# A down stage and its norm in another order, and x0 plus bias made by accumulating transfers

## The chip, the cores and the metric

The kernel runs on all 8 cores of one Trainium2 chip, four on each of its two dies. Each core does its share alone; nothing is sent between cores. The time is device microseconds (us) of the slowest core, median over several executions. The profile is of one execution and shows its slowest core, core 4, unless a core is named.

## The reference, cut to what matters

Four blocks, each followed by a layer norm over 256 features, batch 4, 256 positions:

```
x1   = left * right @ out_W + out_b + x
x1n  = rmsnorm(x1, norm2_w)
mlp  = gelu(x1n @ up1_W + up1_b) * (x1n @ up2_W + up2_b) @ down_W + down_b
x    = layernorm(x + (mlp + x1))          # x2 of the kernel
up   = x @ ternary(W_up).T ; gate = x @ ternary(W_gate).T
x    = layernorm(x + (silu(up) * gate) @ ternary(W_down).T)
...                                       # retention, its norm, a linear layer and the last norm
```

`ternary(w)` is clip(round(w / scale), -1, 1) * scale with scale = mean(|w|). The sum that the first norm sees is mlp + x1 + x, so the input x (here x0) enters twice: once inside x1, once beside it with down_b.

## The kernel before

Each core holds 256 positions of one batch element as two halves of 128 (PAST and OWN) and gives back 128. Weights come in on SP's one queue, all issued in the first 11 us in a fixed order. Each engine runs a list written out by hand; semaphores join them. TensorE fills PSUM banks; a name such as `up1_0` is one filling. `FILLS` (L58) is the order of the fillings; `homes()` deals seven banks out to them in turn, and a filling must wait until the bank's filling before it is drained. `down0` and `down1` take no new bank: they go on in those of `out0` and `out1`, which hold x1 already. `held.clear()` after `down1` gives those two banks back to the turn.

The first feed-forward computes in two parts (hi and lo) to keep float32 precision. Its up stage makes `up1_j` and `up2_j` for j = 0, 1, 2, first j = 0 and 1 together, then 2. ScalarE does `gelu(j)` and `hid_hi`, VectorE `up_product(j)` and `hid_lo`. The down stage (`hidden_product`) adds for each half h eighteen products: hi and lo of pieces 0 and 1, four products with the low weights, then piece 2. Then comes the norm: VectorE's `moments` (bn_stats, bn_aggr), POOL's `power` (variance to the power -1/2), VectorE's `layer_norm`, TensorE's transposes `x2T0` and `x2T1`, ScalarE's `x_hi` and VectorE's `x_lo`. Between these stand the steps that make the ternary weights of the second feed-forward: `absum` on ScalarE, `scale_sum` on TensorE (filling `absum0` to `absum2`), `scale_of` and `ternary_round` on VectorE, `ternary_sign` on ScalarE. After them ScalarE starts the Silu of the second feed-forward (L765).

x0 plus down_b, named `x0b` (in the trace `x_and_bias`), is one POOL instruction, and two products with the identity (`ident`) add it to the `down` banks after the up stage. POOL also sums eight factor matrices by accumulating transfers (`add_factor`, L1172 and L1175), each waiting for the one before. `warm_up` (L341) are products on ones whose result nobody reads.

Of the kernel before, what the change touches and what calls it, by code (L numbers as in the profile page):

```python
# [14 lines left out]
B, S, D = 4, 256, 256  # L15
P = 128
# [28 lines left out]
WIDE_ROWS = {name: n for n, name in enumerate(("norm2_w", "down_b", "gn_w", "gn_b", "f_b"))}  # L45
# [12 lines left out]
FILLS += ["absum0", "up1_0", "up2_0", "up1_1", "up2_1", "absum1", "up1_2", "up2_2", "down0", "absum2", "down1", "x2T0", "x2T1"]  # L58
# [43 lines left out]
def build(nc, x_dram, row_dram, wide_dram, early_dram, table_dram, w_dram, out_dram):  # L102
# [4 lines left out]
    with ctx:  # L107
# [29 lines left out]
        wide_rows = sb("wide_rows", [P, len(WIDE_ROWS), D])  # L137
# [92 lines left out]
        x0b_ready = sem("x0b_ready")  # L230
# [53 lines left out]
        @block.sync  # L284
        def _(e):
            def load(dst, name):
                at, cols = WEIGHTS[name]
                e.dma_start(dst, w_dram[:, at:at + cols]).then_inc(loaded[name], 16)

            for h in range(NH):  # L290
                e.dma_start(x0[:, h], x_dram[:, h]).then_inc(x_loaded[h], 16)  # L291
            load(w_right[:, :, :], "right")
            load(w_left[:, :, :], "left")
            load(w_gates[:, :, :, :], "gates")
            for k in range(NC):
                load(w_up_raw[:, k, :], f"up{k}")
            load(w_out[:, :, :], "out")
            e.dma_start(rows[:, :], row_dram).then_inc(rows_loaded, 16)
            e.dma_start(wide_rows[:, :, :], wide_dram).then_inc(wide_loaded, 16)
            load(raw_ffn["ffn_up"][:, :, :], "ffn_up")  # L300
            load(raw_ffn["ffn_gate"][:, :, :], "ffn_gate")
            load(w_down_raw[:, :, :], "down")
            load(w_qkvg[:, :, :], "qkvg")
            load(raw_ffn["ffn_down"][:, :, :], "ffn_down")
            e.dma_start(tables[:, :], table_dram).then_inc(tables_loaded, 16)
            load(w_o[:, :, :], "o")

            e.wait_ge(out_ready, 1)
            e.dma_start(out_dram, x5[:, :]).then_inc(out_stored, 16)
            e.wait_ge(out_stored, 16)  # L310

        @block.tensor
        def _(pe):
# [108 lines left out]
            scale_sum(0)  # L422
# [11 lines left out]
            for group in (range(FJ - 1), range(FJ - 1, FJ)):  # L434
                keys = []
                for j in group:
                    for n, name in enumerate(("up1", "up2")):
                        keys.append((j, n, open_bank(f"{name}_{j}")))
                        both_passes(keys[-1][-1], up_part(w_up_h, j, n), xh, start=True)
                if 0 in group:  # L440
                    wait_drained(pe, "x1T1")
                for j, n, out in keys:
                    both_passes(out, up_part(w_up_h, j, n), xl)
                for j, n, out in keys:
                    if j == 0:
                        lo_weights_ready(n)
                    both_passes(out, up_part(w_up_l, j, n), xh, stop=True).then_inc(filled, 1)
                if 0 in group:
                    scale_sum(1)

            def hidden_product(name, order, pieces, done, weights, lo_weights=None):
# [37 lines left out]
                else:  # L489

                    for h in order:
                        for j in range(pieces - 1):
                            piece(j, (h,))
                        lo_products(h)
                        piece(pieces - 1, (h,)).then_inc(filled, 1)
                        if h == first:
                            scale_sum(2)


            pe.wait_ge(x0b_ready, 1)  # L500
            for h in range(NH):
                add(open_bank(f"down{h}")[:, 0:D], ident, x0b[:, h])
            hidden_product("down", (PAST, OWN), FJ, 0, w_down_h, w_down_l)

            warm_up(WARM["x2"])
            for h in range(NH):
# [135 lines left out]
        def _(e):  # L642
# [103 lines left out]
            A(w_down_h[:, :, :], w_down_raw[:, :, :], ACT.Copy).then_inc(down_hi, 1)  # L746
            gelu(0)
            gelu(1)
            hid_hi("up2_0", 0)
            absum(4, 2, 0)  # L750
            gelu(2)
            hid_hi("up2_1", 1)
            absum(5, 2, 1)
            hid_hi("up2_2", 2)
            ternary_sign(0, 0)
            A(scratch[:, 2:3], eps_ln[:, :], ACT.Silu)
            ternary_sign(1, 0)
            x_hi("x2T0", 0)
            ternary_sign(0, 1)
            x_hi("x2T1", 1)  # L760
# [75 lines left out]
        def _(e):  # L836
# [183 lines left out]
            down_weights_lo(0)  # L1020
            up_product(0)
            down_weights_lo(1)
            hid_lo(0, 0)
            up_product(1)
            scale_of(1)
            hid_lo(1, 1)
            up_product(2)
            ternary_round(0, 1)
            hid_lo(2, 2)
            ternary_round(1, 0)  # L1030
            moments("down0", "x2_0")
            scale_of(2)
            drains(layer_norm(x2[:, PAST], "down0", "x2_0"), "down0")
            moments("down1", "x2_1")
            x_lo("x2T0", PAST, NH + 1)
            drains(layer_norm(x2[:, OWN], "down1", "x2_1"), "down1")
            x_lo("x2T1", OWN, NH + 2)
# [99 lines left out]
        def _(e):  # L1137
# [73 lines left out]
            for h in range(NH):  # L1211
# [126 lines left out]
```

## Time and profile before

| | |
|---|---|
| median of 3 runs | 89.25 us (88.92 to 89.49) |
| the profiled execution | 89.09 us |
| its span on core 4, the slowest | 87.2 us |
| spans of the 8 cores | 85.1 to 87.2 us |
| busy share PE, DVE, ACT, POOL | 85%, 65%, 61%, 31% |
| HBM read | 12.08 MB, DMA engines nearly full to 35 us |

The execution's time is 1.9 us more than the span, for what lies before its first and after its last instruction. A busy share is an average over stages; which engine the others wait for is read from the chain of waits, stage by stage.

### The profile page before, as it was taken

The page shows a single profiled execution, that of the slowest core. Times are in us where ns is not written, and L with a number is a line of the kernel's source. Part 1 is how long each engine was busy: PE and PEld are TensorE (multiplying, and loading weights), DVE is VectorE, ACT ScalarE, POOL GpSimd, SP SyncE. Part 2 cuts the span into 40 slices and gives each one's busy share as a digit, 9 for nine tenths or more (in the row PEclk, how much of TensorE's full clock was granted, in tenths as well). Part 3 has the DMA queues.
Part 4 walks back from the last instruction along what each step waited for, and adds up shares of the span by engine and source line. Part 5 has one row for each costly group of instructions (what it writes and reads, how often), then busy time and mean ns, then how long its engine had stood idle before and what let it go on. Part 6 is the DMA issues. An engine that isn't in the chain of part 4 may idle for free.

```text
span 87.2 us, 1373 instructions; the slowest of 8 cores (85.1 to 87.2 us)
## 1 busy us (share of the span) xinstructions
PE 73.7 (85%) x466; PEld 60.7 (70%) x466; DVE 57.0 (65%) x128; ACT 53.3 (61%) x110; POOL 27.0 (31%) x53
## 2 busy tenths in 40 slices
PE   4955996999996899997995999979799979999700
PEld 4725895977674799995993799958576635798500
DVE  0060759799877999959954777788557958450070
ACT  4490239899988966877956399982112794331410
POOL 6084410372039045012136030301460963300000
PEclk9998589999999999999999999999999999999998
DMA  0989999999999999913500708070008053000001
GB/s 19 173 206 288 318 319 290 353 362 346 300 326 333 342 332 311 202 19 37 91 0 0 117 3 116 5 108 12 0 8 119 0 60 64 0 0 8 0 0 60
DMA packets 3689, 12.31 MB, mean 141 GB/s; under 512 B 417, under 2 KB 930, under 8 KB 3170
## 3 DMA queue, kind: packets, MB, share of 16 engines
q1 hardware_dynamic: 2450, 10.04, 36.6%
q0 software_dynamic: 1088, 2.10, 15.5%
q10 hardware_dynamic: 144, 0.08, 0.3%
q8 instruction: 4, 0.07, 0.3%
q14 instruction: 3, 0.02, 0.1%
HBM read 12.08 MB, written 0.13 MB: 140 GB/s over the span
## 4 chain that ended last, share of the span: by engine, by line
PE 51%; DVE 16%; ACT 14%; DMA 7%; issue 6%; POOL 2%; SPq 1%; DVEq 0%; POOLq 0%
PE bank L324 42%; DMA w_right<-weights_in 7%; PE unread L341 5%; ACT hidden_hi L726 3%; ACT act_out L765 3%; PE bank L330 3%; DVE w_up_lo L935 2%; DVE conv L899 2%; DVE qz L1091 2%; ACT ffn_down_ternary L731 2%; POOL rs_power L1162 2%; DVE x_lo L976 1%; DVE hidden L1009 1%; SPq L291 1%; ACT abs_out L774 1%
## 5 line engine op out<-in xcount | busy, mean ns | idle before, releaser
L341 PE MATMUL unread<-ones 128*128 128x256 f32 x36 | 11.8, 465 | 1.1 <-POOL ones L1145 1.1
L1175 POOL DMA_DIRECT2D factors<-weights_in x7 | 6.3, 893 | 12.1 <-DMA factors<-weights_in 12.1
L341 PEld LDWEIGHTS unread<-ones 128*128 128x128 f32 x36 | 8.0, 237 | 2.3 <-POOL ones L1145 1.1
L324 PE MATMUL bank<-w_qkvg,x3T 128*128 128x256 f32 (+1 forms) x20 | 5.9, 426 | 0.6 <-ACT x3T L783 0.6
L980 DVE TENSOR_TENSOR hidden_lo<-hidden,hidden_hi 128x512 fp32r<-128x512 f32 x7 | 4.8, 686 | 1.1 <-ACT hidden_hi L726 0.9
L726 ACT ACTIVATE hidden_hi<-hidden 128x512 fp32r<-128x512 f32 x7 | 4.4, 629 | 1.1 <-DVE hidden L1009 0.7
L1162 POOL TENSOR_TENSOR rs_power<-ssq,neg_half 128x1 f32<-128x1 f32 x4 | 2.4, 606 | 7.3 <-ACT squares_out L655 7.2
L324 PE MATMUL bank<-conv,w_gates 128*128 128x128 f32 x32 | 4.0, 277 | 0.8 <-DVE conv L899 0.8
L324 PEld LDWEIGHTS bank<-w_qkvg,x3T 128*128 128x128 f32 x20 | 3.5, 190 | 1.5 <-issue 1.3
L324 PEld LDWEIGHTS bank<-conv,w_gates 128*128 128x128 f32 x32 | 3.8, 192 | 1.0 <-issue 1.0
L324 PE MATMUL bank<-x_hi,w_up_hi 128*128 128x256 f32 x24 | 3.9, 297 | 0.6 <-ACT x_hi L722 0.4
L1049 DVE SCALAR_TENSOR_TENSOR hidden<-bank,qc,act_out 128x512 f32<-128x512 f32 x4 | 3.0, 752 | 1.7 <-ACT act_out L765 1.7
L783 ACT ACTIVATE x3T<-bank 128x256 f32<-128x256 f32 x2 | 0.8, 383 | 5.4 <-PE bank L330 5.4
L1156 POOL TENSOR_SCALAR var_eps<-mv 128x1 f32<-128x1 f32 x4 | 0.9, 228 | 10.3 <-DVE mv L857 10.3
L324 PEld LDWEIGHTS bank<-x0T,w_right 128*128 128x128 f32 x16 | 2.7, 245 | 1.9 <-DMA w_right<-weights_in 1.7
L324 PE MATMUL bank<-x0T,w_right 128*128 128x128 f32 x16 | 2.9, 336 | 1.3 <-DMA w_right<-weights_in 1.3
L935 DVE TENSOR_TENSOR w_up_lo<-w_up_raw,w_up_hi 128x768 fp32r<-128x768 f32 x3 | 4.0, 1349 | 0.0
L324 PE MATMUL bank<-qz,qkT 128*128 128x512 f32 x8 | 3.9, 605 | 0.0
L324 PEld LDWEIGHTS bank<-x_hi,w_up_hi 128*128 128x128 f32 x24 | 3.1, 188 | 1.1 <-DVE x_lo L976 0.5
L737 ACT ACTIVATE act_out<-bank,early 128x256 f32<-128x256 f32 x6 | 2.5, 470 | 2.1 <-PE bank L324 2.0
L324 PE MATMUL bank<-ffn_down_ternary,hidden_lo 128*128 128x256 f32 x16 | 3.4, 295 | 0.4 <-DVE hidden_lo L980 0.4
L911 DVE RECIPROCAL w_rec<-one_tanh 128x256 f32<-128x256 f32 x2 | 3.5, 1753 | 0.1
(206 smaller groups left out, 210.4 us busy)
## 6 DMA issues: line engine op xcount, KB each, us to landing
factors<-weights_in POOLq DMA_DIRECT2D x8, 256.0 KB, 4.4
w_up_raw<-weights_in SPq DMA_DIRECT2D x2, 768.0 KB, 10.2
ffn_up_raw<-weights_in SPq DMA_DIRECT2D x1, 1024.0 KB, 15.7
ffn_gate_raw<-weights_in SPq DMA_DIRECT2D x1, 1024.0 KB, 18.3
w_qkvg<-weights_in SPq DMA_DIRECT2D x1, 1024.0 KB, 22.8
ffn_down_raw<-weights_in SPq DMA_DIRECT2D x1, 1024.0 KB, 25.2
tables<-tables_in SPq DMA_DIRECT2D x1, 838.0 KB, 27.2
w_down_raw<-weights_in SPq DMA_DIRECT2D x1, 768.0 KB, 20.1
```

The lines of the kernel that those rows point to most:

```text
L324: return mm(out, stationary, moving, start=start, stop=stop, skip_group_check=True)
L330: last = nc.tensor.transpose(out[:, c * P:(c + 1) * P], source[:, c * P:(c + 1) * P], ident)
L341: mm(unread[:, 0:S], ones[:, 0:P], ones[:, :], start=True, stop=True)
L726: A(hid_h[:, 2 * j:2 * j + 2, :], hid[:, j % 2], ACT.Copy).then_inc(hid_h_ready, 1)
L737: last = A(act_out[:, j % 2, m, :], bank(f"up1_{j}")[:, m * S:(m + 1) * S], ACT.Gelu, bias=v("up1_b", 2 * j + m))
L765: drains(A(act_out[:, j % 2], chunks(bank(f"fup_{j}")[:, :]), ACT.Silu, scale=qs[:, 0:1]), f"fup_{j}")
L911: V.reciprocal(w_rec[:, h], one_tanh[:, h]).then_inc(rec_ready, 1)
L935: TT(w_up_l[:, k, cols], w_up_raw[:, k, cols], w_up_h[:, k, cols].bitcast(fp32), ALU.subtract).then_inc(up_lo_dve, 1)
L980: TT(hid_l[:, 2 * j:2 * j + 2, :], hid[:, j % 2], hid_h[:, 2 * j:2 * j + 2, :].bitcast(fp32), ALU.subtract).then_inc(hid_l_ready, 1)
L1049: drains(STT(out=hid[:, j % 2], in0=chunks(bank(f"fgate_{j}")[:, :]), scalar=qc[:, :], in1=act_out[:, j % 2], op0=ALU.mult, op1=ALU.mult), ...
L1162: TT(rs_power[:, i:i + 1], base, neg_half[:, :], ALU.pow).then_inc(powers_ready, 1)
L1175: e.dma_start(factors[:, :], w_dram[:, at:at + 2 * D], accum_op=ALU.add).then_inc(loaded["factors"], 16)
```

## The change

Five things are changed.

1. `x0b` is no longer computed on POOL. SP loads x0 into it a second time (two transfers, 128 KB each), and POOL adds down_b by two accumulating transfers from HBM, issued ahead of `power("x1_0")`. `wide_rows` loses the down_b column block.
2. TensorE adds `x0b` to each half right behind that half's transpose `x1T`, ahead of the up stage; `scale_sum(0)` moves behind the first sixteen up products.
3. The down stage does pieces 0 and 1 of both halves, the low weights of both, then piece 2 of each. `scale_sum(2)` moves behind `warm_up` of x2, and `absum2` behind `down1` in FILLS.
4. VectorE and ScalarE lists between the up stage and the second feed-forward are reordered: both moments, both norms, both x_lo, then the last rounds.
5. The transfer of `ffn_down` goes ahead of that of `qkvg`.

```
-FILLS += ["absum0", "up1_0", "up2_0", "up1_1", "up2_1", "absum1", "up1_2", "up2_2", "down0", "absum2", "down1", "x2T0", "x2T1"]
+FILLS += ["absum0", "up1_0", "up2_0", "up1_1", "up2_1", "absum1", "up1_2", "up2_2", "down0", "down1", "absum2", "x2T0", "x2T1"]
...
@@ SP
-            e.dma_start(wide_rows[:, :, :], wide_dram).then_inc(wide_loaded, 16)
+            e.dma_start(wide_rows[:, :, :], wide_dram[:, 0:WIDE_KEPT * D]).then_inc(wide_loaded, 16)
+            for h in range(NH):
+                e.dma_start(x0b[:, h], x_dram[:, h]).then_inc(x0_again, 16)
...
+            load(raw_ffn["ffn_down"][:, :, :], "ffn_down")
             load(w_qkvg[:, :, :], "qkvg")
-            load(raw_ffn["ffn_down"][:, :, :], "ffn_down")
...
@@ TensorE
                 turn(f"x1T{h}", x1n[:, h])
-            scale_sum(0)
+                pe.wait_ge(x0b_ready, 16 * NH)
+                add(open_bank(f"down{h}")[:, 0:D], ident, x0b[:, h])
...
                 if 0 in group:
+                    scale_sum(0)
                     wait_drained(pe, "x1T1")
...
                     for h in order:
                         for j in range(pieces - 1):
                             piece(j, (h,))
+                    for h in order:
                         lo_products(h)
+                    for h in order:
                         piece(pieces - 1, (h,)).then_inc(filled, 1)
-                        if h == first:
-                            scale_sum(2)
-
-
-            pe.wait_ge(x0b_ready, 1)
-            for h in range(NH):
-                add(open_bank(f"down{h}")[:, 0:D], ident, x0b[:, h])
+
             hidden_product("down", (PAST, OWN), FJ, 0, w_down_h, w_down_l)
 
             warm_up(WARM["x2"])
+            scale_sum(2)
...
@@ ScalarE
+            absum(4, 2, 0)
             gelu(0)
             gelu(1)
             hid_hi("up2_0", 0)
-            absum(4, 2, 0)
+            hid_hi("up2_1", 1)
             gelu(2)
-            hid_hi("up2_1", 1)
+            hid_hi("up2_2", 2)
             absum(5, 2, 1)
-            hid_hi("up2_2", 2)
+            A(scratch[:, 2:3], eps_ln[:, :], ACT.Silu)
             ternary_sign(0, 0)
-            A(scratch[:, 2:3], eps_ln[:, :], ACT.Silu)
+            x_hi("x2T0", 0)
             ternary_sign(1, 0)
-            x_hi("x2T0", 0)
+            x_hi("x2T1", 1)
             ternary_sign(0, 1)
-            x_hi("x2T1", 1)
             ternary_sign(1, 1)
...
@@ POOL
+            e.wait_ge(x0_again, 16 * NH)
+            at = WIDE_ROWS["down_b"]
+            for h in range(NH):
+                e.dma_start(x0b[:, h], wide_dram[:, at * D:(at + 1) * D], accum_op=ALU.add).then_inc(x0b_ready, 16)
             power("x1_0")
             power("x1_1")
...
-            e.wait_ge(up_lo_dve, 3)
-            e.wait_ge(wide_loaded, 16)
-            plus(x0b[:, :, :], x0[:, :, :], wide_rows[:, WIDE_ROWS["down_b"], :][:, None, :].to_broadcast([P, NH, D]))\
-                .then_inc(x0b_ready, 1)
```

TensorE around the transposes of x1n, before; `x_and_bias` is x0b, `absums` feed `scale_sum`, `unread` are warm-up products:

```order
L341 MATMUL unread<-ones 128x256 x3
L330 MATMUL bank<-early,x1n 128x128 x4
L415 MATMUL bank<-absums,ones 128x2
L324 MATMUL bank<-x_hi,w_up_hi 128x256 x16
L324 MATMUL bank<-x_lo,w_up_hi 128x256 x16
```

The same place of the changed kernel:

```order
L344 MATMUL unread<-ones 128x256 x3
L333 MATMUL bank<-early,x1n 128x128 x2
L327 MATMUL bank<-x_and_bias,early 128x256
L333 MATMUL bank<-early,x1n 128x128 x2
L327 MATMUL bank<-x_and_bias,early 128x256
L327 MATMUL bank<-x_hi,w_up_hi 128x256 x16
L418 MATMUL bank<-absums,ones 128x2
L327 MATMUL bank<-x_lo,w_up_hi 128x256 x16
```

The two x0b products have moved ahead of all up products; the first of them stands between the two transposes and waits for both accumulating transfers.

TensorE from the warm-up of x2 to the second feed-forward, before (drained5 is the bank of an older filling, drained2 and drained3 are the banks of `down0` and `down1`):

```order
L341 MATMUL unread<-ones 128x256 x3
L330 MATMUL bank<-early,x 128x128 [waits drained5,drained2]
L330 MATMUL bank<-early,x 128x128
L324 MATMUL bank<-x,early 128x256 [waits drained0]
L330 MATMUL bank<-early,x 128x128 [waits drained6,drained3]
L330 MATMUL bank<-early,x 128x128
L324 MATMUL bank<-x,early 128x256 [waits drained1]
```

The same place of the changed kernel:

```order
L344 MATMUL unread<-ones 128x256 x3
L418 MATMUL bank<-absums,ones 128x2 [waits drained2,absums_ready]
L333 MATMUL bank<-early,x 128x128 [waits drained3,drained2]
L333 MATMUL bank<-early,x 128x128
L327 MATMUL bank<-x,early 128x256 [waits drained5]
L333 MATMUL bank<-early,x 128x128 [waits drained4,drained3]
L333 MATMUL bank<-early,x 128x128
L327 MATMUL bank<-x,early 128x256 [waits drained6]
```

With `absum2` dealt out after `down1`, it takes the bank of `down0` and the first transpose, `x2T0`, takes that of `down1`: the transpose of the first half now waits until both halves are normed.

VectorE from the first norm to the second feed-forward, before (L855 and L857 are the moments, L867 the norm, L976 x_lo, L987 a round):

```order
L867 TENSOR_SCALAR x<-bank,mv,rs_power 128x256
L855 BN_STATS stats<-bank 128x6
L857 BN_AGGR mv<-stats 128x2
L976 TENSOR_TENSOR x_lo<-bank,x_hi 128x2x128
L867 TENSOR_SCALAR x<-bank,mv,rs_power 128x256
L976 TENSOR_TENSOR x_lo<-bank,x_hi 128x2x128
L987 TENSOR_SCALAR ffn_gate_raw<-ffn_gate_raw,q_inv 128x2x512
L987 TENSOR_SCALAR ffn_down_raw<-ffn_down_raw,q_inv 128x1024 x2
```

The same place of the changed kernel:

```order
L869 TENSOR_SCALAR x<-bank,mv,rs_power 128x256 x2
L978 TENSOR_TENSOR x_lo<-bank,x_hi 128x2x128 x2
L989 TENSOR_SCALAR ffn_up_raw<-ffn_up_raw,q_inv 128x2x512
L968 TENSOR_REDUCE qs<-bank 128x1
L970 TENSOR_SCALAR qs<-qs 128x1
L972 RECIPROCAL q_inv<-qs 128x1
L974 TENSOR_TENSOR qc<-qs 128x1
L989 TENSOR_SCALAR ffn_gate_raw<-ffn_gate_raw,q_inv 128x2x512
L989 TENSOR_SCALAR ffn_down_raw<-ffn_down_raw,q_inv 128x1024 x2
```

Both norms now stand together ahead of both x_lo; one round and the four small instructions of `scale_of(2)` have moved behind the last x_lo, in front of the round that `ternary_sign(1, 1)` waits for.

## Rows read from the trace of the kernel before

**Rows 1.** The page, chain that ended last: shares by line

```profile
PE bank L324 42%; DMA w_right<-weights_in 7%; PE unread L341 5%; ACT hidden_hi L726 3%; ACT act_out L765 3%; PE bank L330 3%; DVE w_up_lo L935 2%; DVE conv L899 2%; DVE qz L1091 2%; ACT ffn_down_ternary L731 2%; POOL rs_power L1162 2%; DVE x_lo L976 1%; DVE hidden L1009 1%; SPq L291 1%; ACT abs_out L774 1%
```

**Rows 2.** The chain in order of time: start us, us, what

```profile
34.71 0.12 PE bank L415 x2
...
42.51 2.25 PE bank L324 x18
...
48.55 0.42 DVE x_lo L976
48.97 0.68 DVE ffn_gate_raw L987
```

**Rows 3.** TensorE's timeline: start us, us, engine line op, [idle before <-releaser]

```profile
27.33 0.44 PE L330 MATMUL bank<-early,x1n 128*128 128x128 f32 x2 [0.38 <-DVE x1n L939]
...
28.25 1.21 PE L324 MATMUL bank<-x_hi,w_up_hi 128*128 128x256 f32 x8 [0.36 <-ACT x_hi L722]
...
30.79 2.04 PE L324 MATMUL bank<-x_lo,w_up_hi 128*128 128x256 f32 x16
32.67 2.04 PE L324 MATMUL bank<-x_hi,w_up_lo 128*128 128x256 f32 x16
...
37.85 1.03 PE L324 MATMUL bank<-x_and_bias,early 128*128 128x256 f32 x4
38.52 0.59 PE L324 MATMUL bank<-w_down_hi,hidden_hi 128*128 128x256 f32 x2
```

**Rows 4.** POOL's timeline, core 4, same columns

```profile
10.32 0.80 POOL L1172 DMA_DIRECT2D factors<-weights_in  x1
...
20.08 0.40 POOL L1216 TENSOR_SCALAR decay<-w_rec 128x256 f32<-128x256 f32 x1 [0.24 <-DVE w_rec L911]
...
24.81 0.75 POOL L1162 TENSOR_TENSOR rs_power<-ssq,neg_half 128x1 f32<-128x1 f32 x1 [4.33 <-ACT squares_out L655]
```

**Rows 5.** Time to landing of the first factor transfer, L1172, core 4

```profile
DMA to landing us min/median/max: 9.4/9.4/9.4
```

**Rows 6.** The same of the seven accumulating ones, L1175, core 4

```profile
DMA to landing us min/median/max: 4.1/4.4/5.5
```

**Rows 7.** POOL's timeline on core 7: two accumulating transfers

```profile
30.75 0.93 POOL L1175 DMA_DIRECT2D factors<-weights_in  x1
38.67 0.86 POOL L1175 DMA_DIRECT2D factors<-weights_in  x1 [6.99 <-DMA factors<-weights_in]
```

**Rows 8.** Stretches, core 4: us, busy of PE, PEld, DVE, ACT, POOL, PEclk, DMA, GB/s

```profile
4.60:8.00 3.40, 1.50 (x9) 0.93 (x9) 1.40 (x5) 1.98 (x6) 2.51 (x11) 1.00 0.95 247
8.00:11.40 3.40, 3.40 (x15) 3.04 (x14) 2.08 (x8) 0.62 (x2) 1.21 (x3) 0.50 0.98 310
...
24.00:26.00 2.00, 1.90 (x9) 1.51 (x9) 1.46 (x3) 1.75 (x6) 0.75 (x1) 1.00 1.03 333
```

**Rows 9.** VectorE's timeline around the norm

```profile
43.00 0.13 DVE L966 TENSOR_REDUCE qs<-bank 128x1 f32<-128x2 f32 x1
...
43.43 0.14 DVE L972 TENSOR_TENSOR qc<-qs 128x1 f32<-128x1 f32 x1
44.11 0.55 DVE L867 TENSOR_SCALAR x<-bank,mv,rs_power 128x256 f32<-128x256 f32 x1 [0.54 <-POOL rs_power L1162]
...
45.26 0.18 DVE L857 BATCH_NORM_AGGREGATE mv<-stats 128x2 f32<-128x6 f32 x1
...
47.07 0.54 DVE L867 TENSOR_SCALAR x<-bank,mv,rs_power 128x256 f32<-128x256 f32 x1
```

**Rows 10.** ScalarE's timeline: gelu(0) and gelu(1), then up to the first Silu

```profile
33.34 1.77 ACT L737 ACTIVATE act_out<-bank,early 128x256 f32<-128x256 f32 x4 [1.48 <-PE bank L324]
...
46.59 1.14 ACT L731 ACTIVATE ffn_up_ternary<-ffn_up_raw,neg_magic 128x1024 fp32r<-128x1024 f32 x1
...
48.13 0.38 ACT L722 ACTIVATE x_hi<-bank 128x256 fp32r<-128x256 f32 x1 [0.41 <-PE bank L330]
...
50.73 0.67 ACT L765 ACTIVATE act_out<-bank,qs 128x512 f32<-128x512 f32 x1
```

More of the change, by code:

```diff
@@ L44 @@
 ROWS = {name: n for n, name in enumerate(("out_b",))}
-WIDE_ROWS = {name: n for n, name in enumerate(("norm2_w", "down_b", "gn_w", "gn_b", "f_b"))}
+WIDE_ROWS = {name: n for n, name in enumerate(("norm2_w", "gn_w", "gn_b", "f_b", "down_b"))}
+WIDE_KEPT = 4
 WEIGHTS, N_WEIGHTS = spread((
@@ L136, in build @@
         rows = sb("rows", [1, len(ROWS) * D])
-        wide_rows = sb("wide_rows", [P, len(WIDE_ROWS), D])
+        wide_rows = sb("wide_rows", [P, WIDE_KEPT, D])
         eps_ln, neg_half, neg_magic = sb("eps_ln", [P, 1]), sb("neg_half", [P, 1]), sb("neg_magic", [P, 1])
@@ L228, in build @@
         down_hi, down_lo = sem("down_hi"), sem("down_lo")
-        x0b_ready = sem("x0b_ready")
+        x0_again, x0b_ready = sem("x0_again"), sem("x0b_ready")
         absums_ready, scale_step, scales_ready = sem("absums_ready"), sem("scale_step"), sem("scales_ready")
@@ L1020, in _ @@
             down_weights_lo(0)
+            down_weights_lo(1)
             up_product(0)
-            down_weights_lo(1)
+            up_product(1)
             hid_lo(0, 0)
-            up_product(1)
-            scale_of(1)
             hid_lo(1, 1)
             up_product(2)
-            ternary_round(0, 1)
+            scale_of(1)
             hid_lo(2, 2)
@@ L1031, in _ @@
             moments("down0", "x2_0")
-            scale_of(2)
[L1033 to L1037, printed above, removed]
+            moments("down1", "x2_1")
+            drains(layer_norm(x2[:, PAST], "down0", "x2_0"), "down0")
+            drains(layer_norm(x2[:, OWN], "down1", "x2_1"), "down1")
+            x_lo("x2T0", PAST, NH + 1)
+            x_lo("x2T1", OWN, NH + 2)
+            ternary_round(0, 1)
+            scale_of(2)
             ternary_round(1, 1)
@@ L1309 @@
     wide_rows = np.concatenate([wide(a[f"L{n}"]) for n in (
-        "0_attn_norm2_w", "0_attn_down_b", "1_attn_gn_weight", "1_attn_gn_bias", "1_ffn_bias")], axis=1)
+        "0_attn_norm2_w", "1_attn_gn_weight", "1_attn_gn_bias", "1_ffn_bias", "0_attn_down_b")], axis=1)
     ups = np.concatenate([a["L0_attn_up1_W"], a["L0_attn_up2_W"]], axis=1)
```

## The prediction, made before the changed kernel ran

> **What bounds the kernel now.** I read the chain of waits first, for which lines to follow. TensorE's products carry most of it [rows 1]. In order of time [rows 2] it runs without a gap on TensorE from 29.74 us through the up stage, comes to the second half's eighteen down products (42.51, 2.25 us long, 0.125 each), and after them leaves TensorE: VectorE's x_lo at 48.55, a round at 48.97, then ScalarE's first Silu at 50.73 [rows 10]. So the up and down stages are bound by TensorE, and the start of the second feed-forward by VectorE and ScalarE in turn. From that Silu on ScalarE is full, and what follows keeps its length in my sum: the whole change is worth what it does to that one start, 50.73. Then I read TensorE's timeline for the place where x0b moves to [rows 3], POOL's for what comes ahead of the accumulating transfers [rows 4], and the landings of the transfers of the same kind [rows 5 to 7].
>
> **The adds of x0b.** Where they stand now, they take from 37.85 to 38.52, 0.67 us on the chain [rows 3]. In the new place the first fits the 0.38 us in which TensorE waits ahead of the second transpose, the second the 0.36 us before the first up product [rows 3]. Both are free there, if x0b has landed. `scale_sum(0)` comes out of that last gap and stands in the dense stretch: plus 0.12 [rows 2]. So without a wait the down stage starts at 37.85 + 0.12, not at 38.52.
>
> **When x0b lands.** POOL is done with its decay at 20.48 (20.08 + 0.40), and would have idled 4.33 us until the power at 24.81 [rows 4]. The two issues, 0.80 to 0.93 us each [rows 4, 7], fit: they start at 20.55 and about 21.45, and the power isn't held. The reload of x0 stands ahead of the big weights on SP's queue and should be there by then. TensorE waits for both transfers at about 26.95 (27.33 less the 0.38 it idled [rows 3]); that leaves 5.5 us from the second issue. The page bounds this from both sides. Accumulating factor transfers took 4.1 us when the queue was empty [rows 6]. The first factor transfer, issued at 10.32 into full DMA engines, took 9.4 [rows 5], and the accumulating one of core 7, issued at 30.75 before SP's queue ran out, was in at 38.67, 7.9 us [rows 7]. At 24 to 26 us the engines are as full: 1.03 of their time, 333 GB/s [rows 8]. The loaded rows are the nearest. x0b's transfers have half the bytes of the 7.9 us one but as many rows of 128, and there are two; I take 7.2. So x0b is ready at L = 28.65; ends for the range are 25.6 (4.1) and 31 (9.4, and a little for the second behind the first).
>
> The Trainium skill (DMA: Bandwidth & Descriptors, Anatomy of one DMA) puts a transfer issued from GpSimd at about 2.0 us and its bytes at 436 GB/s, which would be 2.3 us here and no wait at all. The trace agrees with neither end of it: 4.1 us is the least for 256 KB, and 7.9 to 9.4 where the engines are full.
>
> **What a late x0b costs.** Behind the waiting add stand the second transpose, x_hi of that half and all up products. From L: 0.05 to wake and 0.33 for the add, then 0.92 from transpose to first up product (27.33 to 28.25), sixteen hi products of 1.88 (30.79 to 32.67), and 0.12 for `scale_sum(0)`; the x_lo products start at L + 3.30 [rows 2, 3]. Before, they started at 30.79. The delay is d = L - 27.5, at least 0.12, and for 28.65 it is 1.2 us. The 0.28 or so that TensorE lost between the first up products is in this already. VectorE and ScalarE get the same shift and no more: between x_hi and gelu(0) ScalarE gains `absum(4)` (about 1.1) but was idle for 1.5 there.
>
> **The down stage.** Thirty-six products of 0.125 are 4.5 us from 37.85 + d: 42.4 + d, where the second half was through at 44.76 before (42.51 + 2.25) [rows 2]. Before, TensorE waited for piece 2's hidden in the middle of it; now all of pieces 0 and 1 and the low weights cover that. The first half's bank is filled six products earlier, 41.6 + d.
>
> **The norm, and the banks.** From filled to moments through took 0.68 (44.76 to 45.44, where L857 ends), from there to the norm 1.1 (43.00 to 44.11), the norm 0.55 [rows 9]. First half: norm at 43.4 + d. POOL makes the powers one by one, so the second half's norm starts about 0.9 later, 44.3, and ends at 44.85 + d (before 47.61). Here the order of the fillings bites: `x2T0` has been dealt the bank of `down1`, so even the first transpose waits for the second norm, 44.85 + d, though its input is there at 43.95. Then as before (47.61 to x_hi at 48.13): x_hi of half 0 at 45.4 + d. ScalarE has `ternary_sign(1, 0)` next, 1.14 [rows 10], and only then x_hi of half 1, 46.7 + d; x_lo of half 1 at 47.1 + d. It was 48.55 before: 1.45 us early, less d.
>
> **The hand-over.** Before, one round (0.68) and one sign stand between this x_lo and the Silu, 2.18 in all [rows 2, 10]. Now VectorE has a round, `scale_of(2)` (43.00 to 43.57, 0.57 [rows 9]) and the round for `ternary_sign(1, 1)`: 47.1 + 0.42 + 0.68 + 0.57 + 0.68 = 49.45, and 1.1 for the sign: 50.55 + d. Against 50.73: 0.2 gained, plus d lost. What was won in the down stage is given back by the bank and by the work put behind x_lo.
>
> **The clock.** TensorE stands still from 26.95 to 28.65, with two short gaps near. On core 4, TensorE was busy 1.50 of the 3.40 us from 4.6 to 8.0, and in the next 3.40 the granted clock was 0.50 (1.2 GHz), with TensorE busy throughout; from then on it was 1.00 (2.4 GHz) [rows 8]. A fall behind the new wait would lie in the dense up stage. 3.40 us at half clock do the work of 1.70, so a fall costs 0 (it doesn't come) to 1.7. Eight cores run and the slowest counts, so I expect it on one of the slow ones, and take 1.1, since some of the slow stretch is wait.
>
> **Other edits**, at nothing. `ffn_down` ahead of `qkvg`: it takes a place that landed 2.5 to 3 us sooner, later by the 384 KB more at some 330 GB/s, about 1.2; `absum(4)` has up to 1 us of slack behind that. If the slack goes, gelu(0) is late. POOL's freed 1.3 us: the factor transfers start sooner, and power("x2_0") must not meet them; `add_factor(2)` is issued by about 38, the moments are through at 42.3. Removing POOL's instruction beside VectorE helps only VectorE, which has slack then.
>
> **Sum**, against the profiled execution's 89.09 (0.16 under the median of 89.25): 89.1 - 0.2 + 1.2 + 1.1 = 91.2.
>
> **Rivals.**
> - A, x0b in time (landing under 6 us): d = 0.12, no fall of the clock, 89.1 - 0.2 + 0.1 = 89.0. This is the case in which the skill's figure for such transfers holds. For it: half the bytes, and 4.1 us when idle. Against: both loaded rows. Chance 0.22.
> - B, the other sign: in time, and the powers of the two halves overlap so that the second norm ends with the first (0.9 sooner), so the bank costs nothing. 89.0 - 0.9 = 88.1. It decides where the landing is under 6 us and the second norm is through by 44.0. Against it: POOL's powers stand in one queue. Chance 0.12.
> - C, the wait without the fall: 90.1. Chance 0.14.
> - D, the second transfer is served only behind the first, L = 31: d = 3.5, 1.5 for the clock, 93.9. For it: two transfers of 128 rows on one queue. Chance 0.12.
> - The forecast, 91.2, or 90.3 to 92.6 by L from 28 to 29.8: 0.40.
>
> Range: 88.5 to 93.4 leaves out B and the most of D, 2 in 10. About 1% is what a measurement of this kernel can tell from no change. Faster by over 1% is B, 0.12. Within 1% (88.4 to 90.1) are A and half of C, 0.29. Slower is the rest, 0.59.
>
> **What would show it.** In the new profile: POOL's two issues at 20.5 and 21.4 and their time to landing, over 6.5 us; TensorE idle some 1.7 us ahead of the first x_and_bias product, released by a DMA, and a stretch of granted clock under 1.00 behind it on a slow core; the down products without a gap; the first x2 transpose released by the second norm; two rounds between the last x_lo and the Silu. The prediction is wrong if x0b lands by 27 us; if the x2 transpose starts ahead of the second norm; or if the Silu comes earlier, relative to the end of the down stage, than 8.2 us.

## The result, and the profile after

| | before | changed |
|---|---|---|
| median | 89.09 us (88.81 to 89.49, 4 runs) | 97.95 us (97.53 to 99.39, 4 runs) |
| the profiled execution | 89.09 us | 97.88 us |
| spans of the 8 cores | 85.1 to 87.2 us | 93.1 to 96.1 us |

The changed kernel is slower by a ratio of 1.098 [1.093, 1.1031]. The forecast was 91.2 us in a range of 88.5 to 93.4; the time lies outside. Its profile shows core 5. Some executions are in a slower state, in which one die takes over 1% longer than the other at a lower mean clock (down to 0.80) or the time is over 1.5% above the kernel's fastest: ratios leave these out, and for r6, r7, r8 and r12, where they shift the median by over 1%, the times of the others are given one by one.

The page of the changed kernel, its line of granted clocks in 40 slices and its chain by line:

```profile
PEclk9999999999996555799999999999999999999996
...
PE bank L327 33%; DMA x_and_bias<-wide_rows_in 14%; DMA x_and_bias<-x_in 14%; SPq L289 3%; ACT act_out L767 3%; PE bank L333 2%; ACT hidden_hi L728 2%; DVE qz L1093 2%; ACT ffn_down_ternary L733 1%; ACT ffn_up_ternary L733 1%; POOL rs_power L1164 1%; ACT ffn_gate_ternary L733 1%; DVE stats L857 1%; ACT abs_out L776 1%; SPq L292 1%
```

Before, TensorE's products had 42% of this list and no transfer of x0b stood in it [rows 1]. Now 28% of the chain are the two kinds of transfer that make x0b: from 6.58 to 34.30 us there is hardly any computation in it. In order of time, start and length in us:

```profile
6.58 13.07 DMA x_and_bias<-x_in
...
19.95 0.63 POOL x_and_bias L1225
20.58 13.68 DMA x_and_bias<-wide_rows_in
...
53.40 0.56 DVE x L869
...
56.27 0.42 DVE x_lo L978
56.70 0.67 DVE ffn_up_raw L989
57.39 1.15 ACT ffn_up_ternary L733
...
59.63 0.67 ACT act_out L767
```

The share of a transfer on this chain isn't what it costs: POOL stood only 0.51 us for the reload of x0 that ended at 19.65, and would otherwise have issued at 19.44. The cost is in the other one. POOL's second accumulating transfer, issued at 20.58, is in at 34.26, and the first product with x0b follows at 34.30. TensorE's timeline of the same core, with the idle time ahead of a row and what ended it:

```profile
25.55 0.38 PE L333 MATMUL bank<-early,x1n 128*128 128x128 f32 x2
34.30 1.22 PE L327 MATMUL bank<-x_and_bias,early 128*128 128x256 f32 x2 [8.37 <-DMA x_and_bias<-wide_rows_in]
...
40.10 2.14 PE L327 MATMUL bank<-x_lo,w_up_hi 128*128 128x256 f32 x16
...
47.08 0.40 PE L327 MATMUL bank<-w_down_hi,hidden_hi 128*128 128x256 f32 x2
...
54.10 0.41 PE L333 MATMUL bank<-early,x 128*128 128x128 f32 x2 [0.50 <-DVE x L869]
```

TensorE stands for 8.37 us between the two transposes, where it stood 0.38 us before [rows 3]. Then the clock: stretches of core 5 (columns as in [rows 8]):

```profile
29.63:36.45 6.82, 2.15 (x7) 1.52 (x7) 0.05 (x1) 0.46 (x2) 0.00 (x0) 0.50 1.04 304
36.45:39.87 3.42, 3.42 (x17) 3.42 (x17) 2.11 (x3) 3.33 (x5) 0.86 (x1) 0.50 0.63 242
39.87:44.00 4.13, 4.13 (x37) 4.13 (x37) 3.27 (x7) 2.34 (x6) 0.00 (x0) 1.00 0.47 65
```

TensorE, idle since 25.93, is granted 0.50 (1.2 GHz) from 29.63 to 39.87. The first part falls in the wait and costs nothing; the up products to 39.87 run at half speed. All eight cores show such a stretch, 6.8 to 10.2 us long, beginning between 28 and 32 us.

**The account.** The x_lo products started at 30.79 [rows 3] and start at 40.10, 9.31 later. From there to the Silu it took 19.94 us (50.73 less 30.79) and takes 19.53, 0.41 less. From the Silu to the end of the span it is 36.47 on both sides (87.2 - 50.73 and 96.1 - 59.63). 9.31 - 0.41 = 8.9, which is the difference of the spans.

### The profile page after: what moved, and what is told of

It reads as the page before. It is cut to its first block, busy times and chain, and to the rows that moved or that the text cites. A ratio compares the mean times of both kernels' runs of the same rounds, so it can differ in the third digit from the quotient of the medians.

```text
span 96.1 us, 1376 instructions; the slowest of 8 cores (93.1 to 96.1 us)
## 1 busy us (share of the span) xinstructions
PE 76.1 (79%) x466; PEld 62.5 (65%) x466; DVE 57.0 (59%) x128; ACT 53.5 (56%) x110; POOL 27.4 (29%) x54
## 2 busy tenths in 40 slices
DMA packets 4265, 12.70 MB, mean 132 GB/s; under 512 B 481, under 2 KB 1506, under 8 KB 3746
## 3 DMA queue, kind: packets, MB, share of 16 engines
q0 software_dynamic: 1376, 2.36, 16.2%
## 4 chain that ended last, share of the span: by engine, by line
PE 36%; DMA 28%; ACT 12%; DVE 8%; SPq 6%; issue 5%; POOL 3%; DVEq 0%; POOLq 0%
PE bank L327 33%; DMA x_and_bias<-wide_rows_in 14%; DMA x_and_bias<-x_in 14%; SPq L289 3%; ACT act_out L767 3%; PE bank L333 2%; ACT hidden_hi L728 2%; DVE qz L1093 2%; ACT ffn_down_ternary L733 1%; ACT ffn_up_ternary L733 1%; POOL rs_power L1164 1%; ACT ffn_gate_ternary L733 1%; DVE stats L857 1%; ACT abs_out L776 1%; SPq L292 1%
## 5 line engine op out<-in xcount | busy, mean ns | idle before, releaser
L327 PE MATMUL bank<-x_and_bias,early 128*128 128x256 f32 x4 | 2.3, 671 | 8.4 <-DMA x_and_bias<-wide_rows_in 8.4
L724 ACT ACTIVATE x_hi<-bank 128x256 fp32r<-128x256 f32 x4 | 1.5, 381 | 11.2 <-PE bank L333 11.2
L978 DVE TENSOR_TENSOR x_lo<-bank,x_hi 128x256 fp32r<-128x256 f32 x4 | 1.7, 421 | 9.6 <-ACT x_hi L724 9.6
L327 PEld LDWEIGHTS bank<-x_and_bias,early 128*128 128x128 f32 x4 | 1.0, 323 | 8.6 <-DMA x_and_bias<-wide_rows_in 8.6
L327 PE MATMUL bank<-x_hi,w_up_hi 128*128 128x256 f32 x24 | 4.9, 379 | 0.0
L327 PEld LDWEIGHTS bank<-x_hi,w_up_hi 128*128 128x128 f32 x24 | 4.6, 281 | 0.3 <-ACT x_hi L724 0.3
```

Of the source, the lines that this page charges most:

```text
L327: return mm(out, stationary, moving, start=start, stop=stop, skip_group_check=True)
```

## The experiments

The theory after this reading: the whole loss is x0b's landing and the clock behind it, and the landing goes by the number of packets that take turns with the full queue of SP. The rivals: it goes by bytes; each transfer waits for the one ahead of it; or the order itself has a price that the wait covers. All edits are against the changed kernel. Medians of the kernel before in the same sets of runs: 89.26 for r1 to r4, 88.88 for r5 to r8, 88.75 for r9 to r12.

### r1: the adds back behind the up stage, transfers as they are

```
-                pe.wait_ge(x0b_ready, 16 * NH)
-                add(open_bank(f"down{h}")[:, 0:D], ident, x0b[:, h])
...
+            pe.wait_ge(x0b_ready, 16 * NH)
+            for h in range(NH):
+                add(open_bank(f"down{h}")[:, 0:D], ident, x0b[:, h])
             hidden_product("down", (PAST, OWN), FJ, 0, w_down_h, w_down_l)
```

> The changed kernel with the two x0b products back behind the up stage, the transfers as changed. If the loss is all in TensorE's wait for x0b and the clock behind it, the wait is gone (x0b landed at 34.3 us, wanted at 38): 89.1 - 0.2 + 0.12 + 0.67 = 89.7 us. If the added transfers or the later ffn_down cost by themselves, it stays at 92 or more.

Measured: 92.0 us (91.48 to 92.49), ratio 1.0292 [1.0193, 1.0392]. 6 us of the 8.9 are gone with the wait. 2.7 are left, where the expectation had 0.6, and the chain of this kernel (core 6) and ScalarE's timeline name part of them:

```profile
9.31 24.26 DMA ffn_down_raw<-weights_in
```

```profile
33.59 1.06 ACT L667 ACTIVATE abs_out<-ffn_down_raw 128x1024 bf16<-128x1024 f32 x1 [2.36 <-DMA ffn_down_raw<-weights_in]
...
34.65 1.55 ACT L740 ACTIVATE act_out<-bank,early 128x256 f32<-128x256 f32 x4
```

ffn_down lands at 33.57, ScalarE waits 2.36 us for it in `absum(4)`, and gelu(0) behind it starts at 34.65 where it started at 33.34 [rows 10]. In the changed kernel this hides behind the wait for x0b. The second part is a fall of the clock near 60 us, on three of the eight cores: from the Silu (52.40) to the end of the span it is 38.0 us instead of 36.5.

### r2: x0b by one POOL instruction in the place of the transfers

```
-            for h in range(NH):
-                e.dma_start(x0b[:, h], wide_dram[:, at * D:(at + 1) * D], accum_op=ALU.add).then_inc(x0b_ready, 16)
+            e.wait_ge(wide_loaded, 16)
+            plus(x0b[:, :, :], x0[:, :, :], wide_rows[:, WIDE_ROWS["down_b"], :][:, None, :].to_broadcast([P, NH, D]))\
+                .then_inc(x0b_ready, 1)
```

The reload of x0 is left out, and `wide_rows` holds down_b again. This is the case of rival A, x0b in time.

> The changed kernel with x0b from one POOL instruction as before, but issued at 20.5 us, ahead of the powers; no reload and no accumulating transfer. If the order of the rest is worth 0.1 to 0.2 us as I summed: 89.0 to 89.4 us (POOL's instruction lies beside the scans on VectorE). If the reorder was worth more than I gave it: under 88.2. If the down order or the banks lose: over 90.

Measured: 90.97 us (90.53 to 92.5), ratio 1.017 [1.0083, 1.0257]. Of the 8.9 us, 7 are the transfers. The miss against 89.0 to 89.4 has two parts. VectorE's timeline on core 5, beside POOL's instruction:

```profile
20.54 1.48 DVE L917 SCALAR_TENSOR_TENSOR lru_b<-sqrt_t,lru_b 128x256 f32<-128x256 f32 x1
...
22.72 0.40 DVE L917 SCALAR_TENSOR_TENSOR lru_b<-sqrt_t,lru_b 128x256 f32<-128x256 f32 x1
```

The same instruction takes 1.48 us beside POOL's and 0.40 without it, and it lies on the chain: 1.1 us. The second part is TensorE's timeline in the second feed-forward's down stage:

```profile
57.07 0.50 PE L325 MATMUL bank<-ffn_down_ternary,hidden_lo 128*128 128x256 f32 x2 [0.35 <-DVE hidden_lo L980]
58.13 0.47 PE L325 MATMUL bank<-ffn_down_ternary,hidden_hi 128*128 128x256 f32 x2 [0.56 <-ACT hidden_hi L726]
58.97 0.79 PE L325 MATMUL bank<-ffn_down_ternary,hidden_lo 128*128 128x256 f32 x2 [0.37 <-DVE hidden_lo L980]
59.56 0.63 PE L325 MATMUL bank<-ffn_down_ternary,hidden_hi 128*128 128x256 f32 x2
```

Pairs that took 0.40 take 0.63 to 0.79: the clock is 0.50 from 58.8 for 3.4 us, on three of the eight cores, the two slowest among them. From the Silu to the end it is 37.54 us (88.7 - 51.16) instead of 36.47. The other five cores show no such stretch and take 36.4 to 36.5.

### r3: eighteen more warm-up products inside the wait

```
                 turn(f"x1T{h}", x1n[:, h])
+                if h == 0:
+                    warm_up(18)
                 pe.wait_ge(x0b_ready, 16 * NH)
```

> The changed kernel with 18 more warm-up products in TensorE's wait for x0b (7.7 us of 8.4). If the clock's fall costs 2.5 us (sixteen up products in 3.70 us against 1.88, and more behind them): 95.4 us, granted clock over 0.97 on every core, the wait for x0b still ending at 34. If the clock costs nothing, 98.

Measured: 97.07 us (96.92 to 97.28), ratio 1.0873 [1.0759, 1.0987]. TensorE on core 6, and stretches of it:

```profile
27.08 7.94 PE L344 MATMUL unread<-ones 128*128 128x256 f32 x36
34.85 0.59 PE L327 MATMUL bank<-x_and_bias,early 128*128 128x256 f32 x2
...
38.26 2.14 PE L327 MATMUL bank<-x_lo,w_up_hi 128*128 128x256 f32 x16
```

```profile
25.00:35.00 10.00, 10.00 (x49) 8.79 (x48) 3.79 (x5) 2.72 (x8) 3.90 (x4) 1.00 1.03 321
...
66.00:69.30 3.30, 3.30 (x17) 3.30 (x16) 1.80 (x5) 0.44 (x2) 0.79 (x2) 0.51 0.00 0
```

The early fall is gone on all eight cores: the x_lo products start 3.41 us after the first x0b product (38.26 - 34.85), not 5.80 (40.10 - 34.30). So the fall cost 2.4 us. But the time falls by only 0.9, for two reasons. On this core the warm-up outlasts the wait: the second transfer, issued at 21.3, lands 12.9 us later, at 34.2, and the first x0b product starts at 34.85. And six of the eight cores now show the later fall, at 63.6 to 66.0 us: here it is 37.7 us from the Silu to the end.

### r4: one accumulating transfer for both halves, 128 rows of 2 KB

```
-            for h in range(NH):
-                e.dma_start(x0b[:, h], wide_dram[:, at * D:(at + 1) * D], accum_op=ALU.add).then_inc(x0b_ready, 16)
+            e.dma_start(x0b[:, :, :], wide_dram[:, at * D:(at + NH) * D].rearrange("p (h n) -> p h n", h=NH),
+                        accum_op=ALU.add).then_inc(x0b_ready, 16)
```

The rows of down_b stand twice side by side in `wide_dram`, so that one row of the transfer is 2 KB.

> The changed kernel with one accumulating transfer of 128 rows of 2 KB in place of two of 128 rows of 1 KB: same bytes, half the packets. If the time to landing goes by packets that take turns with SP's queue: 8 to 9 us from its issue, x0b ready at 28.5 to 29.5, the kernel at 91 to 92.5 us. If it goes by bytes: 13 us as now and 98 us. If two transfers are served one behind the other for another reason than packets, also 8 to 9.

### r12: one accumulating transfer, 256 rows of 1 KB

As r4, but each half's row is taken from a block that does not adjoin the other's, so the same 256 KB go in twice as many pieces.

```
+            rows_of = wide_dram[:, at * D:(at + 2 * NH) * D].rearrange("p (h two n) -> p h two n", h=NH, two=2)[:, :, 0, :]
+            e.dma_start(x0b[:, :, :], rows_of, accum_op=ALU.add).then_inc(x0b_ready, 16)
```

> One accumulating transfer with the same 256 rows of 1 KB that the changed kernel spreads over two (one of 128 rows of 2 KB landed in 9.4 to 10.4 us). If packets set the time: 12 to 13.5 us to landing. If the number of transfers sets it: 9.5 to 10.5.

### r9: the changed kernel, with SP holding back its big loads until x0b is in

```
+            e.wait_ge(x0b_ready, 16 * NH)
             load(raw_ffn["ffn_gate"][:, :, :], "ffn_gate")
```

> The changed kernel, but SP issues ffn_gate and all behind it only when x0b has landed, so its queue runs dry at some 22 us while the accumulating transfers are served. If their 12.4 to 13.7 us to landing come from taking turns with SP's packets: 5 to 7 us now, x0b ready by 27. If they come from the accumulating itself or from two at once: 12 and more still. The kernel's time says little, as the later weights come some 4 us later.

The three are read together. The row of POOL's queue in the pages of the kernel before, the changed kernel, r4 and r12 (packets, MB, share of 16 engines):

```profile
q0 software_dynamic: 1088, 2.10, 15.5%
```

```profile
q0 software_dynamic: 1376, 2.36, 16.2%
```

```profile
q0 software_dynamic: 1232, 2.36, 16.1%
```

```profile
q0 software_dynamic: 1360, 2.36, 15.1%
```

A transfer of 128 rows adds 144 packets, two of them 288, one of 256 rows 272. The time from the first issue to the last landing, over the 8 cores; for the changed kernel it is read up to the first x0b product, 0.04 behind the landing:

| kernel | KB | transfers | packets | us |
|---|---|---|---|---|
| r4 | 256 | 1 | 144 | 9.4 to 10.4 |
| changed, first transfer alone | 128 | 1 | 144 | 9.1 to 10.6 |
| r12 | 256 | 1 | 272 | 12.6 to 14.5 |
| changed, both | 256 | 2 | 288 | 12.7 to 14.4 |
| r9, both, SP's queue held | 256 | 2 | 288 | 4.7 to 5.4 |

r4 and r12 have the same bytes and one transfer each and differ in packets: 3 to 4 us apart. r12 and the changed kernel differ in the number of transfers: the same time. The first two lines have the same packets and differ in bytes by two: the same time, though this is the weaker comparison, as the changed kernel's first transfer had the second in its queue from 0.63 us on. So "one behind the other" is out as a cause, bytes don't account for the times, and beside the full queue packets (here as good as rows) do. Here r9's landing on core 7, both transfers, and the chain's row:

```profile
DMA to landing us min/median/max: 3.2/4.0/4.8
```

```profile
20.93 4.78 DMA x_and_bias<-wide_rows_in
```

The same transfers with the same packets take little more than a third of the time when SP's queue is not full of big loads.

By the fit of the Trainium skill (DMA: Bandwidth & Descriptors, Anatomy of one DMA) such a transfer of 128 KB would take 2.3 us, an estimate from its 2.0 us and 436 GB/s. The nearest row is the 3.2 of r9; beside the full queue the trace disagrees with it, with 9.1 us and more.

In time, r4 gave 95.14 us (93.68 to 95.71), ratio 1.0563 [1.0416, 1.0709]: x0b is in 4.1 us sooner (30.16 on its slowest core), 2.8 us come out, and two cores show the later fall. r12 gave 98.48 in one run. r9, also in one, gave 100.18, and only its landing is read here: it moves the delay to ffn_down, which lands at 40.77.

### r5: the order alone, x0b and its adds as before

```
+            pe.wait_ge(x0b_ready, 1)
+            for h in range(NH):
+                add(open_bank(f"down{h}")[:, 0:D], ident, x0b[:, h])
...
+            e.wait_ge(up_lo_dve, 3)
+            e.wait_ge(wide_loaded, 16)
+            plus(x0b[:, :, :], x0[:, :, :], wide_rows[:, WIDE_ROWS["down_b"], :][:, None, :].to_broadcast([P, NH, D]))\
+                .then_inc(x0b_ready, 1)
```

> The changed order of the down stage, norm and lists, but x0b by POOL's instruction and its two products where the kernel before has them; no added transfer. If the order is worth what I summed: first Silu 0.6 us later than before, 89.7 us. If the shorter way to the up products of the second feed-forward brings the clock's fall behind TensorE's three waits there (seen on 3 of 8 cores of the run with x0b on POOL), 90.5 to 91.2, with a half-clock stretch near 58 to 62 us on some cores. If the order gains by itself: under 89.

The transfers and the reload of x0 are left out.

Measured: 90.66 us (90.22 to 91.12), ratio 1.0231 [1.0158, 1.0304]. So the order has a price of its own, which the changed kernel hides in part behind its wait for x0b. On core 4 the Silu comes 21.22 us behind the start of the x_lo products (51.37 less 30.15) and not 19.94. The expectation had 0.6 of these 1.3 us; TensorE's timeline shows the rest:

```profile
35.47 0.74 PE L325 MATMUL bank<-x_hi,w_up_hi 128*128 128x256 f32 x4 [0.62 <-DVE hidden L1010]
```

TensorE waits for a bank that VectorE's `hidden` empties. In the new list VectorE does both `w_down_lo` (1.81 us) ahead of it, where one stood before, and its round ahead of these takes 1.42 us beside POOL's x0b instruction, as it did before. Seven of the eight cores wait 0.55 to 0.62 us here. In r2, where POOL's instruction lies earlier, there is no such wait. The second part of the price comes later. Stretches of core 4:

```profile
57.20:60.60 3.40, 2.34 (x13) 1.76 (x14) 2.83 (x7) 2.43 (x5) 0.00 (x0) 1.00 0.00 0
60.60:64.00 3.40, 3.40 (x17) 3.31 (x17) 1.27 (x4) 0.00 (x0) 0.79 (x2) 0.50 0.00 0
```

Four of the eight cores show it. From the Silu to the end of the span it is 38.0 us on them (core 4: 37.9) and 36.4 to 36.5 on the others. The reading that r8 and r10 test is a lead of TensorE over ScalarE. The reordered kernel has x2 early, but its Silu no earlier, so TensorE reaches the products of the ternary down weights 4.4 us after the first Silu (r5: 55.79 less 51.37), where it took 5.6 before (56.34 less 50.73). It then waits for the hidden values three times, for 0.36, 0.56 and 0.37 us. Before, these were two shorter waits:

```profile
57.70 0.47 PE L324 MATMUL bank<-ffn_down_ternary,hidden_hi 128*128 128x256 f32 x2 [0.25 <-ACT hidden_hi L726]
58.54 0.51 PE L324 MATMUL bank<-ffn_down_ternary,hidden_lo 128*128 128x256 f32 x2 [0.37 <-DVE hidden_lo L980]
```

Behind the waits stands a dense stretch.

### r10: r5 with a warm-up product in two of these waits

```
+                        if ternary and j == pieces - 1 and halves_of[0] == first:
+                            warm_up(1)
...
+                        if ternary and j == pieces - 2 and halves_of[0] == first:
+                            warm_up(1)
```

> The run with the order alone, plus one warm-up product in each of two of TensorE's waits in the second feed-forward's down stage. If the clock's fall at 58 to 62 us is what that run has over the sum: clock over 0.98 on the cores that were at 0.968, 89.2 to 89.8 us (it was 90.7). If the fall costs nothing, or two products don't stop it: 90.7.

Measured: 90.3 us (89.9 to 90.39), ratio 1.0176 [1.0144, 1.0208]. In the profiled execution no core shows the later fall. Only 0.4 us are gained in the median. The warm-ups cost little, about 0.2 us: from the Silu to the end it is 36.6 to 36.7 us on all eight cores. But half of r5's cores had no fall to lose, and the slowest core is now one of those that start late (88.5 us, against 89.3). What is left over the kernel before lies ahead of the Silu: 21.24 us from the x_lo products to it, as in r5. TensorE on core 0:

```profile
58.80 0.48 PE L325 MATMUL bank<-ffn_down_ternary,hidden_hi 128*128 128x256 f32 x2 [0.56 <-ACT hidden_hi L731]
59.11 0.59 PE L342 MATMUL unread<-ones 128*128 128x256 f32 x2
...
59.98 0.59 PE L342 MATMUL unread<-ones 128*128 128x256 f32 x2
```

### r6: x0b on POOL early, ahead of the recurrence

```
+            e.wait_ge(down_b_loaded, 16)
+            e.wait_ge(conv_ready, NC)
+            plus(x0b[:, :, :], x0[:, :, :], wide_rows[:, WIDE_ROWS["down_b"], :][:, None, :].to_broadcast([P, NH, D]))\
+                .then_inc(x0b_ready, 1)
```

The down_b block is loaded by a transfer of its own ahead of the up weights.

> The changed kernel with x0b from POOL's instruction between the two halves' convolutions (12 us), its down_b block loaded ahead of the up weights; products as changed. If POOL's instruction beside the scans cost the run with x0b on POOL 1.1 us (VectorE's L917 took 1.49 us, 0.41 before): 1 us less than that run, 89.3 to 90.2. If that 1.1 us was not on the path: 91 again.

Measured: 89.98 and 90.35 us; too few for an interval. VectorE's instruction that took 1.48 us in r2 takes 0.41 again, the later fall is still there (clock 0.50 near 58 us on two cores).

### r7: r6, with `absum2` dealt a bank that is free early

```
-        if name in (list(CONTINUES)[-1], AHEAD["fup_0"][0]):
+        if name in ("absum2", AHEAD["fup_0"][0]):
```

The banks of `down0` and `down1` return to the turn one filling later, so that `x2T0` gets another one.

> The same, and absum2 dealt a bank ahead of the release of the two down banks, so that the first x2 transpose needs only the first norm. If the bank holds it as I predicted: it starts 0.8 us earlier, the last x_lo 0.5 to 0.9 earlier, 88.5 to 89.5. If the bank was no wait: no difference.

Measured: 88.41, 89.47, 89.53 and 89.56 us, ratio 1.0059 [1.0007, 1.0111]. The chain on core 7, and a row of TensorE's timeline:

```profile
42.44 0.56 DVE x L869
...
43.03 0.45 PE bank L333 x2
...
48.60 0.66 ACT act_out L767
```

```profile
36.96 0.40 PE L327 MATMUL bank<-w_down_hi,hidden_hi 128*128 128x256 f32 x2
```

The transpose follows the first norm at once; in the changed kernel it stood until the second (53.40 + 0.56, then 54.10). From the first down product (36.96) to the Silu it is 11.64 us, against 12.55 in the changed kernel (47.08 to 59.63): 0.9 for the bank, the size that rival B gave to it by another route. On all eight cores it is 11.62 to 11.64 us.

### r8: r7, with the rounds in VectorE's waits

```
-            x_lo("x2T0", PAST, NH + 1)
-            x_lo("x2T1", OWN, NH + 2)
             ternary_round(0, 1)
+            x_lo("x2T0", PAST, NH + 1)
             scale_of(2)
+            x_lo("x2T1", OWN, NH + 2)
             ternary_round(1, 1)
```

> The same, and VectorE does the round and scale_of(2) in its waits before the two x_lo, so that one round is left between the last x_lo and the Silu. If the hand-over costs as I summed: first Silu another 1.0 to 1.25 us earlier, and TensorE's lead over ScalarE is back to 2.2 us, so no fall of the clock: 86.8 to 87.8 us. If the lists' order is no matter: as the run before.

Measured: 87.05 us, one run. The chain and TensorE's timeline on core 4:

```profile
46.58 2.17 PE bank L327 x16
48.75 0.66 ACT act_out L767
```

```profile
38.28 0.40 PE L327 MATMUL bank<-w_down_hi,hidden_hi 128*128 128x256 f32 x2
...
55.72 0.47 PE L327 MATMUL bank<-ffn_down_ternary,hidden_hi 128*128 128x256 f32 x2 [0.26 <-ACT hidden_hi L728]
56.55 0.50 PE L327 MATMUL bank<-ffn_down_ternary,hidden_lo 128*128 128x256 f32 x2 [0.37 <-DVE hidden_lo L982]
```

The Silu is now released by TensorE's own products, not by a sign; from the first down product (38.28) to the Silu it is 10.47 us, 1.2 less than in r7. TensorE has lost its lead (54.33 less 48.75 is 5.6 again), two waits of 0.26 and 0.37 are left, and no core shows the later fall.

### r11: r8, with POOL's x0b right behind its first transfer's issue

```
+            e.wait_ge(down_b_loaded, 16)
+            plus(x0b[:, :, :], x0[:, :, :], wide_rows[:, WIDE_ROWS["down_b"], :][:, None, :].to_broadcast([P, NH, D]))\
+                .then_inc(x0b_ready, 1)
```

> The run with x0b early, bank and rounds, with POOL's x0b instruction right behind its first transfer's issue (11.1 us) and not behind the first convolution. Beats both kernels if the mechanisms hold: 86.3 to 87.3 us against 89.1. If VectorE's convolution of the first half is held up on the path: 87.5 to 88.

Measured: 87.72 us (86.51 to 87.94, 6 runs) beside 88.75, ratio 0.9854 [0.9801, 0.9906]. This beats both kernels, the one before by some 1.5%. No core shows the later fall in the profile. The 86.3 to 87.3 us of the expectation are missed; its other branch, 87.5 to 88, is what came. Chain of core 7:

```profile
10.81 2.92 DVE conv L901 x5
...
47.39 2.19 PE bank L327 x16
49.58 0.65 ACT act_out L767
```

VectorE's convolution of the first half is held up beside POOL's instruction: its six instructions of L901 take 3.46 us, against 1.66 in r8, where POOL's instruction stands behind them. The wish to have x0b still earlier costs more than r8's place for it, as far as one run of r8 can tell.

The profiled executions side by side, each its slowest core, sorted by what follows the Silu (span less the Silu's start):

| kernel | Silu at, us | Silu to the end, us | waits ahead of the dense stretch, us | later fall |
|---|---|---|---|---|
| before | 50.73 | 36.5 | 0.25, 0.37 | none |
| r8 | 48.75 | 36.5 | 0.26, 0.37 | none |
| r11 | 49.58 | 36.4 | 0.25, 0.37 | none |
| changed, core 5 | 59.63 | 36.5 | 0.35, 0.57, 0.37 | none here |
| r10 | 51.82 | 36.7 | 0.36, 0.56, filled behind | none |
| r2 | 51.16 | 37.5 | 0.35, 0.56, 0.37 | yes |
| r3 | 57.82 | 37.7 | 0.36, 0.56, 0.37 | yes |
| changed, core 1 | 58.45 | 37.7 | 0.35, 0.56, 0.37 | yes |
| r5 | 51.37 | 37.9 | 0.36, 0.56, 0.37 | yes |
| r1, r7 | 52.40, 48.60 | 38.0, 38.0 | 0.36, 0.56, 0.37 | yes |

The later fall costs 1.1 to 1.6 us. In the profiled executions of all fourteen kernels, 80 cores have the three waits and 25 of them show it; none of the 32 cores with the two waits or with the filled ones does. So it comes only with the three waits, but not on every core that has them: why core 5 of the changed kernel is spared and core 1 is not stays open.

## Why the prediction was wrong, by its steps

- **When x0b lands: the step that failed.** POOL's two issues came 0.6 and 0.9 us ahead of the forecast (19.95 and 20.58 on core 5), though the reload of x0 was a little late (POOL waited 0.51 us for it). But "x0b's transfers have half the bytes of the 7.9 us one but as many rows of 128, and there are two; I take 7.2" took a discount for the bytes and no charge for the second transfer's rows. r4 against the first transfer shows no discount for half the bytes, r12 against r4 that 128 rows more are 3 to 4 us. Measured: 13.7 us from the second issue, L = 34.3 for 28.65. The upper end, 31, had the right row (9.4) and "a little" for what is 3 to 4 us.
- **What a late x0b costs: right in form, its clock under-sized.** d = L - 27.5 gives 6.8 us for L = 34.3, and the x_lo products would start at 37.6. They start at 40.10: 2.5 us are the clock, for which 1.1 stood in the sum. The sum allowed for one stretch of 3.40 us, on a slow core and partly covered by the wait; stretches of 6.8 to 10.2 us came on all eight, and on core 5 the fall outlasted the wait by 5.6 us (34.30 to 39.87). r3 takes it away and returns 2.4 from the first x0b product to the x_lo products.
- **The down stage, the norm, the banks, the hand-over: right.** From the start of the down products to the Silu the forecast had 12.70 us (37.85 + d to 50.55 + d); measured 12.55 (47.08 to 59.63). The down products run without a gap; the second norm ends 6.88 us into it (forecast 7.00), and only then the transpose starts; the last x_lo starts 9.19 in (9.25); a round, `scale_of(2)` and a round stand before the sign. r7 and r8 show both brakes by taking them off: 0.9 and 1.2 us.
- **"From that Silu on ScalarE is full, and what follows keeps its length": right on core 5, not a rule.** It is 36.47 on both sides there, but 37.5 to 38.0 wherever the later fall comes, and the order brings it (r5). Had x0b been in time, this would have cost rival A its 89.0: r2, which is its case, came to 90.97. The step looked at who sets the end and not at how often TensorE would wait.
- **Other edits, at nothing.** In r1 ffn_down landed 24.26 us after its issue, at 33.57, within 0.4 of what the step gave. The "up to 1 us of slack" existed only behind a late x0b; r1, without that wait, shows 1.20 to 2.43 us of waiting on the cores, and gelu(0) 1.3 late. Without the added transfers too (r5) four of the cores still wait, 0.55 to 1.61 us. VectorE's slack is gone too where POOL's x0b instruction stays beside its round: the 0.6 us of r5 are TensorE's wait for it. POOL's factor chain didn't meet the powers.
- **The rivals.** D named the place and the sign ("two transfers of 128 rows on one queue") with 0.12 and 93.9 us; by the measured landing its own sum is 89.1 - 0.2 + 6.8 + 2.5 = 98.2, against 97.88. A and B needed a landing under 6 us. r9 reaches that, with SP's queue held, so they describe a queue that this kernel doesn't have. Of the 6.7 us missed (97.88 less 91.2), 5.7 are the landing and 1.4 the clock; the remainder, -0.4, is in the small terms.

## What to carry to other kernels

A small transfer that is issued beside a full queue of big loads is priced by its packets rather than by its bytes, as far as 128 to 256 KB show: take the landing of a row with the same number of rows under the same load, add for every further row, and put such a transfer ahead of the big ones or do the sum on an engine. Before a reorder brings one engine's input forward, look at whether the partner on which it then depends comes forward too: a lead that ends in short waits ahead of dense products can bring a fall of the clock in a stage that nothing was changed in. And a term set at nothing because a wait covers it has to be priced again in each rival in which that wait isn't there.

## What the runs showed of the hardware beyond expectation

- POOL's instruction with two inputs stretches VectorE's beside it: 0.40 to 1.48 us (r2, L917). A round of VectorE, 0.75 us by itself, takes 1.42 beside it, in the kernel before (at 32.24) as in r5:

```profile
31.47 1.42 DVE L988 TENSOR_SCALAR ffn_up_raw<-ffn_up_raw,q_inv 128x1024 f32<-128x1024 f32 x1
```

- Packets of POOL's queue beside a full queue of SP: 144 in 9.1 to 10.6 us, 272 to 288 in 12.6 to 14.5, and 4.7 to 5.4 with SP held. An estimate from these two points, some 10 us for 144 packets and 13.5 for 280, is that 6 us would remain for even a small transfer; it wasn't measured by itself.
- Three waits of 0.35, 0.56 and 0.37 us, each far below the 8.37 of the early stage, stood ahead of a stretch of 3.4 us at 1.2 GHz on one to six of the eight cores, depending on the kernel; waits of 6.9 to 8.7 us gave 6.8 to 10.2 us of it on all eight.
